# Batch preparation spread over the attention steps, and the first MLP's input moved into the last two steps

## What was changed

Only batch 0 is prepared ahead of the loop. Batches 1, 2 and 3 are prepared in steps 0 to 4, 3 to 7 and 6 to 10 of the loop, one piece a step: statistics, normalised rows and their transpose, latents, transpose of the latents, copy of that transpose. The pieces use the PSUM bank of the weighted latents between its uses. The fold is done in step -1. The splits of the query and key weights go to ScalarE and GpSimd, one pair of heads a step, and x and these weights are loaded in smaller parts, the rotation table from ScalarE's queue. The loads of the later weights begin at step 4. The weighting of pair 30 moves ahead of a transpose group, and the transposed input of the first MLP and its gate are computed inside the last two steps. `xT` and one pair of its split tiles get memory of their own for that.

```diff
         score_ps = [banks[:, 2:4], banks[:, 4:6]]
-        xt_ps, latT_ps, fold_ps = bank[2], bank[3], bank[4:6]
-
-
-        x0_in, x_in, wkd_in, wqk0_in, wqk_in, rope_in, wv_in, ident_in, mask_in = (sem(n) for n in (
-            "x0_in", "x_in", "wkd_in", "wqk0_in", "wqk_in", "rope_in", "wv_in", "ident_in", "mask_in"))
+        xa_bank = [bank[4]] + [bank[0]] * (B - 1)
+        xt_ps, lat_ps, latT_ps, fold_ps = bank[6], [bank[7]] + [bank[6]] * (B - 1), bank[6], bank[6:8]
...
@@ -227,7 +232,12 @@
         out_ready = sem("out_ready")
 
 
-        U_BASE = B
+        U_BASE = 0
+
+
+        def rows_step(m, past):
+            c, at = divmod(m.at - past, 3)
...
+
+                at = slice(NT * c, NT * (c + 1))
+                sp.dma_start(x_sb[:, at], x_view[:, at]).then_inc(x_in[c], 16)
+
+            def load_pairs(first, last):
+                for i in range(2):
+                    sp.dma_start(wqk_raw[:, first:last, i * P:(i + 1) * P],
+                                 wqk_view[:, first:last, 2 * i * P:(2 * i + 1) * P]).then_inc(wqk_in[last - 2], 16)
+
+            load_rows(0)
             sp.dma_start(ident[:], t["ident"]).then_inc(ident_in, 16)
             sp.dma_start(wkd[:], t["wkd"]).then_inc(wkd_in, 16)
-            wqk_view = t["wqk"].rearrange("h p n -> p h n")
-
-            def load_pairs(first, last, done):
-                for i in range(2):
-                    sp.dma_start(wqk_raw[:, first:last, i * P:(i + 1) * P],
-                                 wqk_view[:, first:last, 2 * i * P:(2 * i + 1) * P]).then_inc(done, 16)
-
-            load_pairs(0, 2, wqk0_in)
-            sp.dma_start(x_sb[:, NT:], x_view[:, NT:]).then_inc(x_in, 16)
+            load_pairs(0, 2)
+            load_rows(1)
+            load_pairs(2, 3)
+            load_rows(2)
             sp.dma_start(mask[:], t["mask"]).then_inc(mask_in, 16)
-            sp.dma_start(wvu[:], t["wvu"]).then_inc(wv_in, 16)
-            sp.dma_start(wot[:], t["wot"]).then_inc(wv_in, 16)
-            for u in range(2):
-                for f in range(2):
-                    sp.dma_start(rope[bass.ds(HD * u + f, HD // 2, step=2)],
-                                 t["rope"][HD * u + HD // 2 * f:HD * u + HD // 2 * (f + 1)]).then_inc(rope_in, 16)
-            load_pairs(2, PAIRS, wqk_in)
...
-            for at in range(-FRONT, 0):
+            for at in range(-FRONT, 4):
                 step(Step(at))
-            sp.wait_ge(wqk_hi, 3)
-            sp.wait_ge(wqk_lo, PAIRS // 2)
-            sp.wait_ge(wqk_lo2, 1)
+                if at == -3:
+                    load_rows(3)
+                    load_pairs(3, 4)
+                elif at == -2:
+                    load_pairs(4, 5)
+                    sp.dma_start(wvu[:], t["wvu"]).then_inc(wv_in, 16)
+                    sp.dma_start(wot[:], t["wot"]).then_inc(wv_in, 16)
+                elif at < 2:
+                    load_pairs(at + 6, at + 7)
+            sp.wait_ge(wqk_hi, PAIRS - 1)
+            sp.wait_ge(wqk_lo, PAIRS)
             sp.wait_ge(late_set, 2)
-
-            sp.wait_ge(wout_ps, NT)
-            sp.wait_ge(lat_ps_done, B)
-            at = 0
+            sp.wait_ge(wout_ps, 2)
+            at = 4
...
                 nc.gpsimd.tensor_tensor(by_lane(w_lo[:, at]), by_half(wqk_raw[:, at]), by_lane(w_hi[:, at].bitcast(F32)),
                                         ALU.subtract).then_inc(wqk_lo, 1)
 
             nc.gpsimd.memset(disp_t[:].bitcast(F32), 0.0).then_inc(late_set, 1)
             nc.gpsimd.memset(spread_f[:], 0.0).then_inc(late_set, 1)
-            for c in range(B):
-                inv_std(c + 1, ln1_vareps[:, c], ln1_rstd[:, c])
-                if c == 1:
-                    weights_low(0)
-                    weights_low(1)
+            inv_std(1, ln1_vareps[:, 0], ln1_rstd[:, 0])
+            weights_low(0)
+            weights_low(1)
 
             def rope_sum(m, ahead, i):
...
+                if m.at <= 2:
+                    weights_low(m.at + 5)
                 if m.exists(2):
                     normalise(m, 2, 1)
+                if rows_step(m, 0) is not None:
+                    c = rows_step(m, 0)
+                    inv_std(c + 1, ln1_vareps[:, c], ln1_rstd[:, c])
                 if m.rows_ready(PAIRS) is not None:
...
@@ -627,6 +646,10 @@
                     rotate(m, 3, 0)
                 if m.exists(1):
                     row_recip(m, 1, 3)
+                if rows_step(m, 2) is not None:
+                    xt_low(rows_step(m, 2))
+                if rows_step(m, 3) is not None:
+                    latent_low(rows_step(m, 3))
                 if m.exists(2):
                     row_max(m, 2, 0)
                 if m.exists(3):
@@ -634,6 +657,10 @@
                 if m.exists(2):
                     row_max(m, 2, 1)
                     row_recip(m, 2, 0)
+                if rows_step(m, 0) is not None:
+                    ln1_stats(rows_step(m, 0))
+                if rows_step(m, 1) is not None:
+                    ln1_centred(rows_step(m, 1))
                 if m.rows_ready(PAIRS) is not None:
                     b = m.rows_ready(PAIRS)

...
-            dve.wait_ge(rope_in, 64)
-            for c in range(1, B):
-                latent_low(c)
-                if c + 1 < B:
-                    xt_low(c + 1)
-                if c + 2 < B:
-                    ln1_centred(c + 2)
-                if c == 3:
-                    dve.wait_ge(wqk_hi, 3)
-                    at = slice(PAIRS // 2, PAIRS)
-                    V.tensor_tensor(by_lane(w_lo[:, at]), by_half(wqk_raw[:, at]), by_lane(w_hi[:, at].bitcast(F32)),
-                                    ALU.subtract).then_inc(wqk_lo2, 1)
-
-            dve.wait_ge(u_out, U_BASE)
-            over_pairs(step)
-
-
-            attention_over(dve)
-
-            def choose(c):
-
-                dve.wait_ge(gate_ps, c + 1)
-                V.tensor_copy(gsc[:], bank[1][:, 0:NT * 2].rearrange("p (i e) -> p i e", e=2)).then_inc(gate_read, 1)
-                dve.drain()
-                V.tensor_tensor(first[:], gsc[:, :, 0], gsc[:, :, 1], ALU.is_ge)
-                dve.drain()
-                if c:
-                    dve.wait_ge(xe_ps, c)
-                for i in range(NT):
-                    last = V.tensor_scalar(xm[:, i], xns[:, NT * c + i], first[:, i:i + 1], 1.0, ALU.mult, ALU.mult)
-                last.then_inc(xm_done, 1)
-
...
                 dve.wait_ge(xa_hi, c + 1)
                 if c:
                     dve.wait_ge(hid_ps, NMLP * HC * c)
-                V.tensor_tensor(xs_lo[0][:], bank[0][:], xs_hi[0][:].bitcast(F32), ALU.subtract).then_inc(xa_lo, 1)
+                V.tensor_tensor(xs_lo[0][:], xa_bank[c][:], xs_hi[0][:].bitcast(F32), ALU.subtract).then_inc(xa_lo, 1)
+
+            over_pairs(step, last=LAST - 1)
+            mlp_low(0)
...
+            def latents(c):
+                act.wait_ge(lat_ps_done, c + 1)
+                A.copy(lat_full[:], lat_ps[c][:])
+                A.copy(lat2[:, c * S:(c + 1) * S], lat_ps[c][:]).then_inc(lat_hi_done, 1)
+
+            def latents_by_token(c):
+                act.wait_ge(latT_done, c + 1)
+                A.copy(lat_tok[:, c].rearrange("p (i l) -> p i l", l=LAT),
+                       latT_ps.rearrange("p (i l) -> p i l", l=2 * LAT)[:, :, 0:LAT]).then_inc(tok_done, 1)
+
+            def output_weights(half):
+
+                act.wait_ge(wout_ps, half + 1)
+                A.copy(w_out[:, 4 * half:4 * half + 4].rearrange("p h d -> p (h d)"), fold_ps[half][:]).then_inc(wout_done, 1)
+
+            def pair_high(h):
+                act.wait_ge(wqk_in[h - 1], 32)
+                A.copy(by_lane(w_hi[:, h:h + 1]), by_half(wqk_raw[:, h:h + 1])).then_inc(wqk_hi, 1)
+
             def step(m):
+                if m.at == -3:
+                    latents_by_token(0)
+                    pair_high(2)
+                if -2 <= m.at <= 2:
+                    pair_high(m.at + 5)
                 if m.exists(1):
                     exponent(m, 1, 2)
                     exponent(m, 1, 3)
+                if rows_step(m, 3) is not None:
+                    latents(rows_step(m, 3))
+                if rows_step(m, 4) is not None:
+                    latents_by_token(rows_step(m, 4))
+                if m.exists(1):
                     pt_copy(m, 1, 0)
                     pt_copy(m, 1, 1)
...
                     pt_copy(m, 1, 3)
-
-
+                if m.at == LAST - 2:
+                    mlp_input(0)
+                if m.at == -1:
+                    output_weights(0)
+                    output_weights(1)
+                if rows_step(m, 1) is not None:
+                    xt_high(rows_step(m, 1))
+
+
+            for u in range(2):
+                for f in range(2):
+                    act.dma_start(rope[bass.ds(HD * u + f, HD // 2, step=2)],
+                                  t["rope"][HD * u + HD // 2 * f:HD * u + HD // 2 * (f + 1)]).then_inc(rope_in, 16)
             xt_high(0)
```

(212 more changed lines are left out.)

32 lines of the change are left out of this document (7 added, 25 removed).

## The computation

```python
# block 1: causal attention, 16 heads of 64, latent keys and values
q = x @ wq.T
kv_latent = x @ w_kv_down.T              # 64 wide
k, v = kv_latent @ w_k_up.T, kv_latent @ w_v_up.T
q, k = rope(q), rope(k)
probs = softmax(q @ k.T / 8 + causal)    # per head, 512 x 512
out = (probs @ v) @ wo.T
# block 2: MLP with top-1 routing over 2 experts, plus a shared MLP
gate = x @ gate_w.T
y = relu(masked_e @ w1_e + b1_e) @ w2_e + b2_e   # e = 0, 1, and shared
# blocks 3 and 4: feature-map attention; top-2 of 16 experts plus a shared MLP
```

## The kernel as it stood

| | us |
|---|---|
| median of 3 runs | 595.04 |
| lowest, highest | 592.61, 595.38 |
| profiled execution: its time, its span | 594.67, 592.9 |
| TensorE matmul (PE) busy | 548.6 (93%) |
| VectorE (DVE) busy | 371.2 (63%) |
| GpSimd (POOL) busy | 342.2 (58%) |
| ScalarE (ACT) busy | 331.7 (56%) |

### One profiled run, no edit

One profiled execution on the slowest core, in us unless ns is written; L12 is line 12 of the kernel. 1 busy time (PEld: TensorE's weight loads), 2 busy tenths in 40 slices (PEclk: granted clock), 3 DMA queues, 4 the chain that ended last, 5 costly groups with the idle time before them and its releaser, 6 DMA issues.

```text
span 592.9 us, 10438 instructions
## 1 busy us (share of the span) xinstructions
PE 548.6 (93%) x3656; PEld 392.1 (66%) x3656; DVE 371.2 (63%) x994; ACT 331.7 (56%) x846; POOL 342.2 (58%) x465
## 2 busy tenths in 40 slices
PE   1857899999999999999999999989999999999996
PEld 1534566656666565666656566669888888779875
DVE  4635666666866667776667666248535657858744
ACT  2423767667666776667666676663645454362440
POOL 3215666666788776988666986213224556646613
PEclk9998999999999999999999999999999999999998
DMA  8411333222111111111111110000000000000001
GB/s 205 92 40 50 107 115 112 85 90 64 54 54 46 63 36 54 55 49 58 37 72 37 55 54 35 1 2 2 0 1 1 2 0 1 2 1 19 19 2 35
DMA packets 19892, 26.78 MB, mean 45 GB/s; under 512 B 3264, under 2 KB 10560, under 8 KB 19584
## 3 DMA queue, kind: packets, MB, share of 16 engines
q1 hardware_dynamic: 19840, 26.12, 13.7%
HBM read 8.28 MB, written 1.05 MB: 16 GB/s over the span
## 4 chain that ended last, share of the span: by engine, by line
PE 57%; POOL 15%; DVE 11%; DMA 6%; issue 4%; ACT 4%; DVEq 2%; SPq 1%; POOLq 0%; ACTq 0%
PE banks L1302 10%; PE banks L1132 9%; PE banks L1139 8%; PE banks L1178 8%; POOL probs L425 6%; DMA rope_s<-rope_b 5%; PE banks L1189 3%; POOL k_rot L417 3%; DVE rope_b L605 2%; PE banks L1121 2%; POOL yc L434 1%; POOL xns L434 1%; PE banks L1379 1%; PE banks L1381 1%; PE banks L1380 1%
## 5 line engine op out<-in xcount | busy, mean ns | idle before, releaser
L932 ACT ACTIVATE probs<-banks,negmax 128x512 f32<-128x512 f32 (+3 forms) x256 | 132.0, 525 | 65.0 <-DVE negmax L611 62.7
L425 POOL TENSOR_SCALAR probs<-probs,recip 128x512 f32<-128x512 f32 (+3 forms) x256 | 132.6, 532 | 52.4 <-DVE recip L617 52.4
L611 DVE TENSOR_REDUCE negmax<-banks 128x2 f32<-128x1024 f32 (+3 forms) x128 | 102.2, 819 | 61.4 <-PE banks L1132 61.2
L1139 PEld LDWEIGHTS banks<-ident,probs 128*128 128x128 f32 x640 | 69.1, 141 | 67.7 <-issue 40.9
L1139 PE MATMUL banks<-ident,probs 128*128 128x128 f32 x640 | 97.5, 283 | 5.3 <-POOL probs L425 3.6
L1132 PE MATMUL banks<-k_rot,q_rot 64*128 64x256 f32 (+3 forms) x512 | 96.8, 476 | 3.4 <-POOL k_rot L417 3.4
L396 POOL TENSOR_TENSOR rstd<-vareps,minus_half 128x4 f32<-128x4 f32 x27 | 27.6, 1023 | 85.0 <-DVE vareps L562 84.9
L1178 PE MATMUL banks<-pt,lat_tok 128*64 128x256 f32 (+3 forms) x512 | 76.0, 439 | 0.0
L417 POOL TENSOR_TENSOR q_rot<-rope_a,rope_s 128x512 f32<-128x512 f32 x32 | 40.8, 1274 | 48.2 <-DMA rope_s<-rope_b 48.2
L943 ACT COPY pt<-banks 128x512 f32<-128x512 f32 x64 | 37.9, 592 | 39.4 <-PE banks L1139 39.4
L605 DVE TENSOR_TENSOR rope_b<-banks,rope 128x512 f32<-128x512 f32 x64 | 44.0, 687 | 17.6 <-PE banks L1110 14.2
(11 more groups left out here) (175 smaller groups left out, 960.4 us busy)
## 6 DMA issues: line engine op xcount, KB each, us to landing
rope_s<-rope_b SPq DMA_DIRECT2D x128, 128.0 KB, 2.0
w<-in_w SPq DMA_DIRECT2D x2, 768.0 KB, 4.3
rope<-in_rope SPq DMA_DIRECT2D x4, 256.0 KB, 9.9
we<-in_we SPq DMA_DIRECT2D x2, 512.0 KB, 3.5
x_sb<-in_x SPq DMA_DIRECT2D x1, 768.0 KB, 7.2
wqk_raw<-in_wqk SPq DMA_DIRECT2D x2, 384.0 KB, 12.2
out_x<-x_sb SPq DMA_DIRECT2D x3, 256.0 KB, 2.3
wvu<-in_wvu SPq DMA_DIRECT2D x1, 512.0 KB, 7.7
```

Of the source, the lines that this page charges most:

```text
L425: last = nc.gpsimd.tensor_scalar(cols, cols, recip[:, par, k, u:u + 1], 1.0, ALU.mult, ALU.mult)
L611: V.tensor_reduce(negmax[:, par, k], score_ps[k % 2][:, :, 0:n], AX.X, ALU.max, negate=True).then_inc(max_done, 1)
L932: last = A.activation(probs[par][:, u, query_tile_at(j):query_tile_at(j + 1)], score_ps[k % 2][:, u, 0:P * (j + 1)], ACT.Exp, bias=negmax[ ...
L1139: last = tr(ps[:, at + (j - kt) * P:at + (j - kt + 1) * P], probs[m.parity(ahead)][:, u, query_tile_at(j) + kt * P:query_tile_at(j) + (kt ...
```

## A guess before measuring

TensorE was taken to bound the steady loop, so only its idle time could be won: -7.8 - 1 + 1 + 2 - 1 = -6.8 us, or 588.2; predicted 588.5 us, range 584.5 to 593.5.

## Measured

Faster: a run takes 3.1% less time than it did.

| | before | after |
|---|---|---|
| median, us | 594.28 (4 runs, 592.61 to 595.38) | 576.6 (4 runs, 575.95 to 577.25) |
| profiled span, us | 592.9 | 574.7 |
| TensorE matmul busy, us | 548.6 | 541.5 |

The ratio is 0.9687, with a 95% interval of 0.9657 to 0.9717: the change wins 17.7 us, where some 6.5 had been forecast.

A forecast was written before the change was run, and what follows sets the result against it.

The forecast's parts named there:

- Bound and place: Steady attention loop: TensorE bounds it, 108.89 of 110 us matmul; the change can only win time in which TensorE is idle.
- The start of the first projection: Ahead of the loop: the first projection moves from 35.85 us to about 12, some 24 us earlier.
- what comes back: From 11.92 to 37 us: only 7.8 us of TensorE idle time is won; the rest is paid in full steps.
- The filling of the pipeline: Between 37 and 60 us: 7.4 us idle stays; fold hides perhaps 1 us, loads beside first swaps cost about 1.
- The loop's disturbance: Eleven loop steps: new pieces ahead of row maxima and exponents, and shared bank 6, cost 0.2 us each, 2 in all.
- The end: Last 20 us, 1.8 idle: earlier transpose and gate and the moved weighting win 1 us.
- The other side: Whole kernel: pieces not hidden, +11 + 3 - 7.8 - 1, about 600 us; slower by over 0.5% given 0.06.
- The rival of steps longer by 1 us each: Loop: waits for bank 6 and delayed maxima lengthen steps by about 1 us each, +11 us; no separate chance given.
- swaps that queue behind the weight loads: Swaps wait behind weight loads, costing 3 us, in the case giving about 600 us; no separate chance given.

## Looking back

### Why the prediction was wrong

**The main cause.** The kernel wins 17.7 us mainly because the preparation of batches 1 to 3 no longer stands ahead of the loop: with only that put back (and the transpose of batch 0's latents with it) the changed kernel took 592.6 us in place of 576.6, so 15 to 16 us go with it. In the prologue the preparation was a chain through ScalarE, VectorE, GpSimd and TensorE that held everything else up; the first projection stood at 35.85 us and now stands at 12.21, and with the preparation put back it stood at 33.05. In the loop TensorE's matmuls for it are paid, 4.7 us, while the other engines' part costs TensorE little: its idle time between steps 0 and 10 rose from 1.0 to 2.2 us. The reordered end brings 2.2 us. What the fold, the splits of the weights and the smaller loads bring by themselves is not shown. With the preparation put back their 4.6 us of lead at step -1 were gone by step 28, where that kernel stands as the kernel before does (357.42 and 357.38 us); but 3.7 us of waits for GpSimd take part in this, and the changed kernel has 0.2.

**Bound and place: right.** TensorE bounds the loop (108.6 of 110 us in the changed kernel). Work added to it there is paid: doing the preparation's matmuls twice cost 4.6 us between steps 0 and 10, against 4.7 us of matmul time.

**The start of the first projection: right.** Forecast at about 12 us, some 24 us earlier; measured 12.21, earlier by 23.6.

**The step that failed: what comes back.** The prediction counted as won only the 7.8 us in which TensorE was idle between 11.92 and 37 us, and let the rest of the 24 us, some 16, be paid in the loop "one for one"; that term was mis-sized by half. Measured, the lead fell from 23.7 to 15.5 us, so 8.2 came back in all. TensorE's busy time in the prologue was no price for the loop, because the same matmuls took about twice as long there: the fold 4.5 us (1.96 in step -1), a group of four transposes 1.1 us (0.43 is what one adds in the loop), a 128x512 matmul 0.63 us (0.39). At the loop's durations the moved work is 2.0 us of fold, 4.7 of preparation and 0.4 for the transpose of batch 0's latents, 7.1 us, not 16. The other 1.1 are the balance of smaller effects: 1.8 us of the loop's growth are not those matmuls and 1.8 us went in step -1, mostly by the clock, while some 2.5 were won in the filling and after step 10. Durations of like matmuls in the prologue and in the loop of the kernel before would have told.

**The clock column of the prologue misleads.** It shows 1.00 there in the kernel before (15 to 30 us), but the matmuls take 0.63 us, as they do between 55 and 57 us where it shows 0.50, the level of 1.2 GHz; at 2.4 GHz they take 0.40. That TensorE starts at the lower clock and that activity releases it is stated by the Trainium skill, page "TensorE: Matmul & The Clock Gate", section "What's actually happening"; the trace agrees, as the full durations come to stay at about 57 us before and 34.9 us after. The clock records of the kernel before begin only at 50.2 us and agree with the durations from there on; what stands ahead of the first record is what the column shows as 1.00. The same page warns, under "Seeing it yourself", that the recorded clock events can be unreliable; in this trace the events agree with the durations, and it is the stretch without any that misleads.

**But the lower clock was not what made the prologue long.** With extra matmuls that kept TensorE at its fast durations for most of the prologue of the kernel before, the first projection moved by 2.1 us only, and the kernel took 592.7 us. With TensorE's preparation doubled there, which also brought the full clock, it moved by 1.4 us. The low clock matters here because it inflated the price that the prediction read.

**The filling of the pipeline: two terms of 1 us each did not come, and they cancelled.** The fold was to hide 1 us in idle time there; it took its full 1.96 us in step -1. The loads beside the first lane swaps were to cost 1 us; TensorE's first wait for rotated keys fell from 3.43 to 1.62 us. It is also 1.6 us with the preparation put back, so it belongs to the other parts of the change; that the later weights are now loaded from step 4 on is the likely reason, not tested alone. The idle time there was put down to rotation and swap; 3.4 of its 8.7 us between steps -3 and 0 are waits for ScalarE's exponents.

**The loop's disturbance: about right in size.** 2 us were charged for eleven steps. The loop grew by 6.5 us between steps 0 and 10; less the 4.7 us of matmuls, 1.8 remain, of which 1.1 are more idle time of TensorE. Its waits there are 1.1 us for ScalarE's exponents, as feared, and 0.2 each for VectorE and GpSimd; none for the shared bank shows.

**The end: right in direction, its size too small.** 1 us was forecast and 2.2 measured, over a stretch of 22 us from the last 64x512 scores to the first hidden matmul. TensorE's idle time in it went from 2.4 to 0.8 us, and its matmuls took 0.6 us less. The window that was read began at 380 us and missed a wait of 0.6 us for GpSimd before it.

**The other side.** The rival of steps longer by 1 us each did not come: from step 0 to 10 they grew by 0.65 us on average. Nor did its swaps that queue behind the weight loads: the wait for the first rotated keys grew shorter, as said above.

### What to carry to other kernels

Price work that is to be moved by its durations in the place where it will run: a busy share in a prologue that runs at the lower clock held about twice the work's price in the loop here (4.5 us of fold became 1.96). Ask of a prologue how long its chain of engines is, rather than how idle the bounding engine is in it: 24 us of prologue could be bought off here with 7 us of matmuls. And read what a moved piece costs in the changed kernel's own trace too: the kernel with the preparation put back had 3.7 us of waits for GpSimd in the first steps that the changed one did not have, so the difference of the two is not the price of the piece alone.

### What the runs showed of the hardware

More matmuls made the kernel before faster: with TensorE's preparation of three batches doubled in the prologue it took 590.91 us against 595.63. The doubled transposes kept TensorE busy from 14.7 us on, the 128x512 matmul fell from 0.63 to 0.40 us at about 18 us, and eight transposes then took 1.09 us, as four did before. In the kernel before TensorE was busy for 12.67 of the 15 us from 15 to 30, and its 128x512 matmuls stayed at 0.63 us, at the lower clock; the clock column gave 1.00 there, and only the durations show it.
